# Two-layer gated cross-attention and low-rank experts in fp32: small tables moved in SBUF, and the order of some transposes

## The edit

The small tables ms, tiny, kw, kwb and rt move from behind the large regions to just behind r_kt, and a pad follows them, so that what stands behind begins at a multiple of 512 bytes from r_w again. r_p3 (pt_last and mm) is rounded up in the same way. For the next pairs q = 2, 3, 4 and 7 (`joint`), the transposes of a11 move from behind P7 to behind P3, where those of a12 are, and the order of the splits follows. The transposes of mm of one pair stand together behind P6 in every pair from 2 on.

```diff
+        ms = [own(f"ms{i}", [P, 2, TPB]) for i in range(B)]
+        tiny = own("tiny", [P, 24])
+        kw = own("kw", [P, FB])
+        kwb = own("kwb", [P, FB])
+        rt = own("rt", [P, NT])
+        top[0] += (r_w - top[0]) % (P * WORD)
         r_sq = region(3 * TB * WORD)
...
-        r_p3 = r_g + 3 * HD
+        r_p3 = r_g + -(-3 * HD // (P * WORD)) * P * WORD
+        assert (r_p3 - r_w) % (P * WORD) == (r_sq - r_w) % (P * WORD) == 0
...
-        LOWS = ("a22", "a11", "s1", "s3", "a12", "s2", "s4")
+        joint = [PLAIN < q < (NT - TPB) // 2 - 1 or q == NP - 1 for q in range(NP)]
+        LOWS = [("a22", "a11", "a12", "s1", "s3", "s2", "s4") if joint[q] else ("a22", "a11", "s1", "s3", "a12", "s2", "s4")
+                for q in range(NP)]
...
+                    if joint[q]:
+                        ahead[4] = []
+                        ahead[5] = [("zt", q, "a11"), ("zt", q, "a12"), ("sum_high", q, "s3"), ("sum_high", q, "s2"),
+                                    ("sum_low", q, "s1"), ("sum_high", q, "s4"), ("bias", t1), ("sum_low", q, "s3"),
+                                    ("sum_low", q, "s2")]
...
-                extra = {2: [("mt", t), ("mt", t + 1)]} if attends else {1: [("mt", t)], 2: [("mt", t + 1)]}
+                extra = {2: [("mt", t), ("mt", t + 1)]}
```

More of the change, by code:

```diff
@@ L199, in build @@
         csum = at("csum", [P, S_ALL], F32, r_a21)
-        ms = [own(f"ms{i}", [P, 2, TPB]) for i in range(B)]
-        tiny = own("tiny", [P, 24])
         tg, nbt, bqs, bq2, rsk, cb, mhalf, sc, ones = (
@@ L205, in build @@
         vecs = own("vecs", [P, 5, FB])
-        kw = own("kw", [P, FB])
-        kwb = own("kwb", [P, FB])
-        rt = own("rt", [P, NT])
         small = own("small", [P, 120])
@@ L353, in build @@
                 z_slot[p, name], z_free[p, name] = free.pop(0)
-            for name in (() if plain(p) else LOWS):
+            for name in (() if plain(p) else LOWS[p]):
                 low_no[p, name] = len(low_no) + 1
```

## The computation

```python
x = x + tanh(g_xattn) * cross_attention(layernorm(x), ctx, Wq, bq, Wk, bk, norms)
xn = layernorm(x)
base = xn @ W_base.T + b_base                       # 2048 x 1024 by 1024 x 1024
gate = softmax(xn @ W_gate.T); thr = sigmoid(xn @ W_thr + b_thr) * 0.125
w = relu(gate - thr); w = w / sum(w)                # 8 experts
h = einsum('nd,erd->ner', xn, A_w)                  # rank 16 per expert
moe = einsum('ner,ne,eor->no', h, w, B_w) * 2.0
x = x + tanh(g_ffn) * (base + moe)
```

## The kernel as it stood

| what | before |
|---|---|
| time, median of 3 runs (lowest, highest) | 472.81 us (472.65, 473.05) |
| profiled execution: its time, its span | 472.19 us, 470.4 us |
| TensorE matmul, share of the span | 99% |
| TensorE weight load | 85% |
| VectorE, ScalarE, GpSimd | 77%, 37%, 26% |
| TensorE share of the chain that ended last | 91% |
| granted TensorE clock, mean | 1.0 |

### One profiled run, no edit

How to read it: one execution, slowest core, us unless ns; L and a number is a source line. 1 busy time by engine, 2 the same in 40 slices (tenths; PEclk the granted TensorE clock), 3 DMA queues, 4 the chain that set the end, 5 groups by cost and what they waited for, 6 DMA issues and landing times.

```text
span 470.4 us, 6945 instructions
## 1 busy us (share of the span) xinstructions
PE 466.0 (99%) x2481; PEld 398.0 (85%) x2481; DVE 361.7 (77%) x750; ACT 173.2 (37%) x349; POOL 120.0 (26%) x107
## 2 busy tenths in 40 slices
PE   8999999999999999999999999999999999999997
PEld 7898999998888888888888888888888888888886
DVE  1777996868889968779987979867786678877633
ACT  5847531331225215126336525242251522414200
POOL 0020511003344343346253206040140402204000
PEclk9999999999999999999999999999999999999999
DMA  8995129758677387576479650311305031050202
GB/s 315 410 412 219 77 91 388 327 180 301 191 250 242 136 265 272 214 286 219 166 265 424 265 178 0 114 67 51 130 0 180 0 127 53 2 178 1 90 1 90
DMA packets 22114, 84.40 MB, mean 179 GB/s; under 512 B 2624, under 2 KB 3904, under 8 KB 19264
## 3 DMA queue, kind: packets, MB, share of 16 engines
q1 hardware_dynamic: 21792, 83.81, 48.9%
q10 hardware_dynamic: 288, 0.15, 0.1%
HBM read 61.93 MB, written 22.02 MB: 178 GB/s over the span
## 4 chain that ended last, share of the span: by engine, by line
PE 91%; DMA 4%; DVE 1%; SPq 1%; ACT 1%; issue 0%; DVEq 0%
PE bank L775 11%; PE bank L779 11%; PE bank L777 11%; PE bank L655 7%; PE bank L693 7%; PE bank L691 7%; PE bank L692 7%; PE bank L748 5%; PE bank L536 4%; DMA wq_raw<-wq_dram 4%; PE bank L750 2%; PE bank L677 2%; PE bank L676 2%; PE bank L678 2%; PE bank L727 2%; PE bank L728 2%
## 5 line engine op out<-in xcount | busy, mean ns | idle before, releaser
L1566 POOL TENSOR_TENSOR small<-small,tiny 128x1 f32<-128x1 f32 (+2 forms) x25 | 23.6, 943 | 168.1 <-DVE small L1192 141.6
L1546 DVE SCALAR_TENSOR_TENSOR xs<-bank,tiny,xs 128x512 f32<-128x512 f32 (+1 forms) x61 | 43.4, 739 | 23.6 <-PE bank L779 18.1
L691 PE MATMUL bank<-xth,gram 128*128 128x512 f32 x144 | 57.3, 398 | 0.0
L693 PE MATMUL bank<-xtl,gram 128*128 128x512 f32 x144 | 56.3, 391 | 0.0
L692 PE MATMUL bank<-xth,gram 128*128 128x512 f32 x144 | 56.1, 390 | 0.0
L775 PE MATMUL bank<-wh_B,zh 128*128 128x512 f32 x116 | 47.0, 405 | 0.0
L775 PE MATMUL bank<-wh_T,zh 128*128 128x512 f32 (+1 forms) x116 | 46.6, 402 | 0.0
L1594 POOL TENSOR_TENSOR sq_sum<-sq_sum,sq 128x512 f32<-128x512 f32 x24 | 32.1, 1336 | 56.9 <-DVE sq L1374 56.9
L779 PE MATMUL bank<-wh_B,zl 128*128 128x512 f32 x116 | 45.6, 393 | 0.0
L777 PE MATMUL bank<-wl_B,zh 128*128 128x512 f32 x116 | 45.4, 391 | 0.0
L779 PE MATMUL bank<-wh_T,zl 128*128 128x512 f32 (+1 forms) x116 | 44.7, 386 | 0.0
(11 more groups left out here) (200 smaller groups left out, 1130.4 us busy)
## 6 DMA issues: line engine op xcount, KB each, us to landing
xst<-x_dram SPq DMA_DIRECT2D x16, 512.0 KB, 4.2
xz<-xt_dram SPq DMA_DIRECT2D x16, 512.0 KB, 7.6
out_dram<-xs SPq DMA_DIRECT2D x14, 512.0 KB, 2.7
xa<-x_dram SPq DMA_DIRECT2D x12, 512.0 KB, 3.5
x<-xa SPq DMA_DIRECT2D x12, 512.0 KB, 2.9
xs<-x SPq DMA_DIRECT2D x12, 512.0 KB, 4.1
wq_raw<-wq_dram SPq DMA_DIRECT2D x8, 512.0 KB, 14.1
t_raw_T<-wb_dram SPq DMA_DIRECT2D x4, 1024.0 KB, 17.0
```

Source lines behind the costliest of these rows:

```text
L691: pe.matmul(acc[:, :], gram[:, g, 0, :], xth[b % 2][:, r, :], start=r == ROWS[j][0], stop=False)
L693: done = pe.matmul(acc[:, :], gram[:, g, 0, :], xtl[b % 2][:, r, :], start=False, stop=r == ROWS[j][-1])
L1546: dve.scalar_tensor_tensor(out=xs[slot][:, cols], in0=bank[n_bank][:, 0:hi - lo], scalar=tg[:, 1:2], in1=xs[slot][:, cols], op0=ALU.mult, ...
```

## On the chip

New time over old: 0.9963, so close to no change.

The kernel with the change takes 470.89 us (median of 6 runs, 469.96 to 471.43) against 472.73 us before (6 runs, 472.2 to 473.05): the ratio is 0.9963, with a 95% interval of 0.9952 to 0.9973. That is 1.84 us by the medians.

What follows compares the result with a forecast made beforehand. TensorE, busy 99% of the span, was taken to bound the kernel; 0.76 us, 0.3 us and 0.1 to 0.2 us were summed to a 1.2 us gain, giving 471.6 us, 8 times in 10 between 470.5 and 473.2 us.

Steps and rivals of the forecast that it cites:

- TensorE's own pace counts, as it hardly waits: Whole kernel: TensorE is busy 99% of the span, so only its own pace counts unless the new order makes it wait.
- 3 to 4 ns for each Strassen matmul whose loaded tile lay 128 bytes off, 0.76 us in all: Strassen products in off slots: 18 products of 12 matmuls, 216 x 3.5 ns = 0.76 us gained.
- Part of the spread has another cause, as s3 of pair 5 (a Strassen product of 12 matmuls) was slow in a slot that did not move: Pair 5, aligned slot 1: 232 ns a matmul, so only 3 to 4 ns of the 6 ns spread go to addresses.
- Nothing from products in slots that did not move: Strassen products in unmoved slots: the sum has no term for them, counting only the 18 products in off slots.
- 0.3 us from the low-rank and attention matmuls: Low-rank and attention matmuls load mth and pt from off addresses: some 150 at the same price, 0.3 us gained.
- 0.1 to 0.2 us from joining transposes, as some twelve groups fewer have hardly a fixed price: Transpose groups: no fixed price above 0.03 us each, so some twelve fewer save 0.1 to 0.2 us.
- P1 of the next pair could wait for VectorE: Strongest counter-case: VectorE evicts late, P1 waits 0.5 us or more in four pairs, addresses not the cause; then 474.5 us.

## Afterwards

### Why the prediction was right, and where its steps missed

The time, 470.89 us against 471.6 forecast, lies in the range, and the cause named first is the cause: the addresses. With the addresses changed alone, the kernel took 470.87 us against 472.91; with the new order but the regions put back 128 bytes off, 472.42 us; with every tile shifted by the same 128 bytes, 470.86 us. What counts is that the tile which TensorE loads as weights and the one which it streams against it have the same address modulo 512. Where they differ by 128 bytes, a step (from the start of one matmul of 512 columns to the start of the next) takes 232 ns and does not settle; where they agree, it falls to 226.7 ns. The kernel before had 18 of its 49 Strassen products, two thirds of its low-rank matmuls and 48 of its 64 attention matmuls at such a difference.

Step by step:

- *TensorE's own pace counts, as it hardly waits.* Right: shorter steps of 1.75 us in sum turned into a span 1.3 us shorter, and 0.37 us of the rest were lost in the one pair told of below.
- *3 to 4 ns for each Strassen matmul whose loaded tile lay 128 bytes off, 0.76 us in all.* Near: 232.4 to 228.2 ns a step, 0.72 us.
- *Part of the spread has another cause, as s3 of pair 5 (a Strassen product of 12 matmuls) was slow in a slot that did not move.* Right, and the cause stays open. That product stands behind transposes and fell from 232 to 228 ns a step in all five other kernels, also with the order changed alone and every address as before, so it was not slow by its address. After transposes a product's first step is long (306 to 319 ns, the switch included), the next ones take mostly 224 to 236, and they come down to 227 within 3 to 10 steps; in the kernel before, this one took all 10.
- *Nothing from products in slots that did not move.* The sum leaves them out, and this term was missed: 31 of them gave 0.44 us. Nine of them, behind head products, a product of an off slot or a last attention tile, gave 0.18 us. These gain with the addresses alone (0.18 us) and nothing with the order alone, which fits a price that an off tile leaves on the product behind it. The other 19, behind transposes, gave 0.25 us; they also gain 0.17 us with the addresses alone and 0.20 us with the order alone, and for them no single cause is shown.
- *0.3 us from the low-rank and attention matmuls.* Mis-sized, by the arithmetic itself: some 150 matmuls at 3.5 ns are 0.53 us. Measured: 0.27 us for the low-rank and 0.32 us for the attention matmuls, 0.59 us together. A third of the low-rank ones had no difference to lose, as their streamed tile was off by the same 128 bytes.
- *0.1 to 0.2 us from joining transposes, as some twelve groups fewer have hardly a fixed price.* The count was off: among the Strassen products of pairs 1 to 7, 29 groups of transposes become 21, eight fewer. The price was near: a group of four cost 0.45 to 0.46 us before, one of eight 0.88 to 0.89. What a join saves is the settling behind a group: P3 then follows P7 without transposes between them, and with the whole change its steps fell from 231.4 to 226.7 ns in three of the four pairs that lead up to a joined one. With the order changed alone the kernel took 472.19 us, a ratio of 0.9986 (0.9977 to 0.9995), so the gain was above 0.2 us by that run; its trace shows 0.25 us of it in three joined pairs. On top of the addresses it added nothing to the time: 470.89 us with both, 470.87 us with the addresses alone. In the traces the three pairs are still 0.05 to 0.06 us shorter each with both, but pair 1 takes 0.36 us longer.
- *P1 of the next pair could wait for VectorE.* It did not. The wait came elsewhere: P7 of pair 1 waited 0.35 us for VectorE to empty its bank, which in VectorE's order stands behind statistics of a tile that DRAM delivered at 283.31 us, 0.67 us later than before. TensorE was only 0.29 us earlier there. Pair 1 was as long in the two other kernels that have the new order and the moved tables (28.35 and 28.39 us, against 27.95 us with either alone). Why the tile comes later against TensorE in these three was not settled.

So the forecast had the main cause and its price right. That the time came out 0.7 us below the forecast is the sum of terms left out or too small, less the wait in pair 1 that it did not see.

The Trainium skill, in "TensorE: Matmul & The Clock Gate", section "Step-by-step: what each phase is for", says that TensorE has two independent SBUF read ports, so that loading the next weights takes no read bandwidth from the running matmul. The trace agrees as far as the load goes into hiding: 188 ns under a step of 227. In the last 2% it does not fit: the step depends on where the loaded tile lies against the streamed one, 232 against 227 ns, and the measurement decides. That the two reads meet somewhere is inferred from this; no run shows where.

### What to carry to other kernels

Where a matmul engine is busy throughout, read the step from start to start for the same operation on different buffers: a spread of 2% between buffers that differ only in where they lie can be a sign of addresses, and a pad or a few small tables moved into a gap then repair it without one instruction changed. Judge a slow product together with what ran just before it, since its first steps carry the price of a switch: one product here was as slow as the others for another reason. And before counting a gain, look for the wait that is only just not there: in pair 1 a bank was free 0.42 us ahead of its product, and a tile 0.67 us later used that up.

### What the runs showed of the hardware

All at a granted clock of 0.999 to 1.0, the upper level (2.4 GHz), in every run's profile:

- The settled step of a 128x512 matmul with fp32r operands was 226.7 ns with loaded and streamed tiles at one address modulo 512, whether that was 128 or 256, and about 232 ns, without settling, where they differed by 128. Other differences do not occur in these long matmuls, but for 64 bytes in 16 of them (2 to 3 ns a step slower before than after); so no run tells whether the address counts modulo 512 or modulo 256. In the slow case the steps repeat a pattern (P2 of pair 2 before: 241, 233, 230, 232, 228, 230, 233, 241, 232, 231, 232 ns; with the addresses alone: 227 or 226 in all eleven).
- After a switch to transposes and back, a product needs 3 to 10 steps to come down to 227 ns even when everything has one address modulo 512 (s3 of pair 5 with the addresses alone: 314, 233, 230, 227, then 226 or 227; P3 of pair 2: 318, 231, 236, 228, 233, 230, 227). What makes it few or many was not settled.
- The short matmuls of the head, of 276 and 138 columns, whose streamed tiles lie at many addresses modulo 512 in every kernel here, took 236 ns a pair whether their loaded tiles were moved or not (30.19 and 30.25 us in all).
